# Retention stage of a fused eight-layer kernel: the norm's statistics open VectorE's step, ahead of the rotated queries

## The diff under test

VectorE's part of the norm is cut in two functions. `statistics` (wait for the load of x, BN_STATS, BN_AGGR) now opens the step; the rotated queries follow; `normalize` (wait for the inverse root, `ret_ln_xn`, `ret_xs`) comes after them. No instruction is added or taken away but register instructions for semaphore values, and the programs of the other four engines are as they were.

```diff
                 def step(b, u, ahead=True, front=True, middle=True, tail=True, end=True):
                     nu = 1 - u
+                    if ahead:
+                        statistics(b + 2, u)
                     if front:
                         dve.wait_ge(xT_r, after(b + 2))
                         dve.tensor_tensor(q_parts[:, :, :, :], q_ps[:, :, :, :],
...
                         dve.tensor_tensor(qT[:, :, :], q_parts[:, 0], q_parts[:, 1], ALU.add).then_inc(qT_r, 1)
                     if ahead:
-                        layer_norm(b + 2, u)
+                        normalize(b + 2, u)
...
-                def layer_norm(n, v):
+                def statistics(n, v):
                     dve.wait_ge(x_loaded[v], loads(n, v))
                     ln.statistics(dve, n, x[v][:, :])
+
+                def normalize(n, v):
                     dve.wait_ge(xT_r, after(n))
                     ln.normalize(dve, n, x[v][:, :])
...
-                layer_norm(0, 0)
+                statistics(0, 0)
+                normalize(0, 0)
```

## What the kernel has to compute

```python
def retention_forward(Q, K, V):                    # 16 heads of 16
    q = _xpos(split(Q, HEAD), downscale=False)     # x * cos + rotated(x) * sin
    k = _xpos(split(K, HEAD), downscale=True)
    scores = jnp.einsum('bhsd,bhtd->bhst', q, k) * D[None]    # D: decay mask
    out = jnp.einsum('bhst,bhtd->bhsd', scores, v)
x = x + jnp.tanh(g_xattn[0]) * retention(_layernorm(x), ctx_1024, ctx_1024)
```

## Where the time went without the edit

| | |
|---|---|
| median of 3 runs | 1832.0 us (1828.65 to 1832.22) |
| the profiled execution's own time | 1838.59 us |
| its span, first to last instruction | 1836.4 us |
| TensorE, VectorE, ScalarE, GpSimd busy, share of the span | 78%, 66%, 32%, 20% |
| the first retention instruction of VectorE, and the last | 7.61 us, 136.97 us |

### Profiler output for the unedited kernel

How to read it: one execution, slowest core, us unless ns; L and a number is a source line. 1 busy time by engine, 2 the same in 40 slices (tenths; PEclk the granted TensorE clock), 3 DMA queues, 4 the chain that set the end, 5 groups by cost and what they waited for, 6 DMA issues and landing times. The chain is left out here.

```text
span 1836.4 us, 32252 instructions
## 1 busy us (share of the span) xinstructions
PE 1431.1 (78%) x9741; PEld 1195.3 (65%) x9741; DVE 1202.8 (66%) x3015; ACT 592.9 (32%) x1724; POOL 366.9 (20%) x523
## 2 busy tenths in 40 slices
PE   4767999999999984580623577888789899889998
PEld 2336888888888874470521256666568688778887
DVE  5885667666777764789596857777645366445554
ACT  2331211221221212240210146666523466533232
POOL 4760000000000001100003433444323111122221
PEclk9668999999999996595865569999989899989999
DMA  5541211211211215354526258788512222200000
GB/s 185 178 149 33 58 29 29 57 29 29 57 29 38 49 27 138 102 161 56 126 68 183 88 143 180 177 184 183 119 58 72 68 81 83 60 19 17 23 17 17
DMA packets 194667, 156.14 MB, mean 85 GB/s; under 512 B 18806, under 2 KB 184519, under 8 KB 192296
## 3 DMA queue, kind: packets, MB, share of 16 engines
q1 hardware_dynamic: 163636, 125.26, 27.5%
q10 hardware_dynamic: 30964, 30.08, 5.5%
HBM read 108.47 MB, written 45.76 MB: 84 GB/s over the span
## 5 line engine op out<-in xcount | busy, mean ns | idle before, releaser
L720 DVE TENSOR_TENSOR moa_oe<-moa_mask,moa_ogT 128x1024 fp32r<-128x1024 bf16 x128 | 155.4, 1225 | 36.4 <-PE moa_k_ps L93 33.3
L91 PE MATMUL moa_k_ps<-moa_w_out_hi,moa_oe 128*128 128x256 f32 x512 | 150.4, 294 | 13.6 <-DVE moa_oe L720 13.6
L92 PE MATMUL moa_k_ps<-moa_w_out_lo,moa_oe 128*128 128x256 f32 x512 | 144.1, 282 | 0.0
L93 PE MATMUL moa_k_ps<-moa_w_out_hi,moa_oe 128*128 128x256 f32 x512 | 143.7, 281 | 0.0
L2009 PE MATMUL L_b_ps<-L_v,L_pT 128*128 128x128 f32 x1024 | 131.2, 287 | 1.2 <-issue 1.2
L2009 PEld LDWEIGHTS L_b_ps<-L_v,L_pT 128*128 128x128 f32 x1024 | 124.8, 201 | 6.8 <-issue 6.6
L91 PEld LDWEIGHTS moa_k_ps<-moa_w_out_hi,moa_oe 128*128 128x128 f32 x512 | 97.1, 190 | 22.4 <-issue 16.8
L1666 POOL TENSOR_TENSOR L_att<-L_masked,L_mask_add 128x512 f32<-128x512 f32 x64 | 81.4, 1272 | 151.2 <-DVE L_masked L1738 151.2
L687 DVE COPY_PREDICATED moa_v_sel<-moa_onehot,moa_y_ps 128x512 f32<-128x512 int32 x112 | 82.3, 735 | 35.3 <-DVE moa_v_sel L687 29.7
L1068 PE MATMUL proj_kv_ps<-proj_cT,L_wk 128*128 128x128 f32 x256 | 37.7, 295 | 85.8 <-PEq L1147 64.8
L1999 PE MATMUL L_r_ps<-ident,L_prob 128*128 128x128 f32 x512 | 77.3, 283 | 32.7 <-DVE L_pT L1722 26.1
(11 more groups left out here) (341 smaller groups left out, 3830.5 us busy)
## 6 DMA issues: line engine op xcount, KB each, us to landing
bounce<-L_rel SPq DMA_DIRECT2D x64, 258.0 KB, 4.9
moa_mask<-chosen SPq DMA_DIRECT2D x32, 512.0 KB, 5.9
L_shifted<-bounce SPq DMA_DIRECT2D x64, 256.0 KB, 4.4
L_values<-proj_v ACTq DMA_DIRECT2D x32, 136.0 KB, 2.1
L_v<-L_values SPq DMA_DIRECT2D x32, 136.0 KB, 2.9
ret_staged_values<-in_w_value_dram ACTq DMA_DIRECT2D x8, 512.0 KB, 3.8
ret_staged_outputs<-in_w_out_dram ACTq DMA_DIRECT2D x8, 512.0 KB, 4.0
ret_cT<-in_ctxT_pairs_dram SPq DMA_DIRECT2D x16, 256.0 KB, 2.9
```

The costliest lines, as they stand in the source:

```text
L91: pe.matmul(out, x_hi, w_hi, start=first, stop=False)
L92: pe.matmul(out, x_hi, w_lo, start=False, stop=False)
L93: return pe.matmul(out, x_lo, w_hi, start=False, stop=last)
L720: dve.tensor_tensor(oe[e % 2][:, :, :, :].rearrange("p a m s -> p a (m s)"), mask[:, e, :, :].rearrange("p m s -> p (m s)").unsqueeze(1).t ...
```

## On the chip

Change in run time: -0.55%.

The changed kernel takes 1818.0 us in the median (1816.45 to 1828.2, 10 runs) against 1830.9 us for the kernel before, measured beside it (1828.12 to 1833.0, 10 runs): ratio 0.9945, 95% interval 0.993 to 0.9961, that is 7.1 to 12.8 us faster. (The two medians alone lie 12.9 us apart, at the edge of that interval.) The forecast was 1819.8 us in a range of 1815 to 1834. The time is met; the traces show that the stage gave 7.3 us where the sum said 12.3, so a good part of the agreement is luck.

A forecast was written before the change was run, and what follows sets the result against it. VectorE was taken to bound the stage, held by GpSimd's `ret_k_parts`. Even steps giving 4.45 us and others 7.84 made 12.3, net 12.2, off the 1832.0 us median: 1819.8 us, range 1815 to 1834.

The forecast's parts named there:

- What bounds the stage: VectorE fills each 7.50 us step; the end of GpSimd's `ret_k_parts` sets the 3.16 us from BN_STATS to `ret_sc`.
- The price of a won tie: `ret_qT` starts before `ret_k_parts`, which is then late by 0.27 us in even steps and 0.07 in odd ones.
- The price of a lost tie: Rival, chance 0.14: `ret_k_parts` first in even steps, `ret_sc` at 6.12 us, 1.80 us worse a step; 1833.2 us.
- The sum: Over 13 steps, 5 even ones give 4.45 us and 8 others 7.84, together 12.3; net 12.2 us.
- The step that failed: `ret_qT` starts 1.45 us after BN_STATS in even steps, 0.05 us ahead of `ret_k_parts`.
- The root's hold: Variant: the inverse root locks the ports to its end, `ret_k_parts` loses 0.27 us in all 13 steps; gain 10.7 us.
- All steps lose: Rival, chance 0.06: `ret_qT` starts behind `ret_k_parts` in every step; costs 24.3 us at the most, 1856 us.
- another bound: Rival, chance 0.06: late x or TensorE keeps steps between 6.6 and 7.5 us, time between 1824 and 1832.

The follow-up runs named there:

- e6: Kernel before with one added wait, so that GpSimd starts the key products (`ret_k_parts`) behind `ret_xs`; median 1822.5 us, ratio 0.9983, 13 steps 94.32 us.
- e9: Changed kernel with three one-column VectorE memsets at the head of the stage, outside all steps; median 1812.9 us, ratio 0.993, 13 steps 84.00 us.
- e8: Changed kernel with GpSimd reordered: key products before the root, `ret_kT` and the weight split behind `ret_xs`; median 1809.8 us, ratio 0.9927.
- e5: Kernel before, unchanged, executed once more for a second profile; 1827.0 us in all, 96.87 us for the 13 steps.
- e12: Kernel before with three one-column VectorE memsets at the head of the stage; median 1826.6 us, ratio 0.9996, 13 steps 98.13 us.
- e10: Changed kernel with one VectorE memset at the head of the stage; executed once, 1811.4 us in all, 83.96 us for the 13 steps.
- e11: Changed kernel with two VectorE memsets at the head of the stage; executed once, 1811.1 us in all, 83.97 us for the 13 steps.

## Afterwards

### Why the prediction was right and where it was wrong

**What bounds the stage: right, and now shown.** e6 takes the hold away and leaves the wait; `ret_sc` moves by 0.87 us.

**The price of a won tie: right.** The sum put `ret_k_parts` late by 0.32 less the head start: 0.27 and 0.07. It was 0.27 in step 6 and 0.04 in step 5; in e9, with a head start of 0.14, it is 1.44 - 1.27 = 0.17 where that rule gives 0.18. Steps of 6.61 and 6.41 were forecast, 6.62 and 6.37 found.

**The price of a lost tie: right.** The rival put `ret_sc` at 6.12 us, behind three holds in a row; it is at 6.10.

**The sum: right for won steps, wrong in which are won.** The 13 steps gave 7.26 us of the 12.3. With the two lost steps at 6.61 they would have given 7.26 + 2.66 + 2.67 = 12.6, and e9, which loses none, gave 12.9.

**The step that failed** is the start of `ret_qT` in even steps, 1.45 us. It was built from 0.18 for BN_AGGR to `ret_q_parts` and 0.81 from there, with both register instructions at 0.10. The second is right (0.81 in e9 too); the first costs nothing (+0.55 with and without it), and the delay by the code's place, 0.13 and in the first pass 0.42, was not in the sum. The two errors nearly cancel, 1.49 to 1.50 for 1.45, but the margin was only 0.05, and it is gone. The text gave such an estimate an accuracy of "some 0.05 us" and yet put 0.74 on the win; on its own numbers the tie deserved nearer to even odds. I also took the five even steps as all won or all lost; they split.

**The root's hold** (the variant of 10.7 us): in step 5 `ret_qT` runs from 60.39 at its usual 0.43 while the root is under way (60.13 to 60.68), and `ret_k_parts` loses 0.04, not 0.27. The Trainium skill, page "SBUF — State Buffer", section "Who interferes with whom", lets the first to issue keep the port pair for the whole instruction, which it says of VectorE's modes with two ports. These rows speak against that for a tiny root that is under way; the lost steps agree with it for the large instructions. The root is not free of the conflict either: where `ret_qT` starts first, as in e8, the root takes 0.76.

**All steps lose, or another bound: no.** Odd steps kept their 0.25 us, and no step of the loop waited for x or TensorE.

**The time was met partly by luck.** The medians lie 12.9 us apart and the stage gave 7.3, so 5.6 us of that distance come from elsewhere or from the spread of the runs. The profiled pair shows where such differences can lie: of the 17.8 us between the spans 7.0 are the retention stage (110.56 against 103.53 from the first to the last BN_STATS), and 9.9 are the first attention stage, which the change doesn't touch. The kernel before was 6.2 us faster in that stage in e5, so most of the 9.9 is variation from run to run.

### What to carry to other kernels

Where two engines that hold each other start within a few hundredths of a microsecond, don't forecast a winner: price both outcomes, and give the order a margin that survives a shift of 0.4 us, by an order of the queues if need be (e8). A change that seems to gain nothing in half of its steps may only be losing such a race there; three idle instructions outside the loop, as in e9, are a cheap test for it (a test and no cure: in e12 the same three cost 1.25 us of the stage). Where a hold is removed, look for the next instruction that the same GpSimd work will lie under, as e6 did for `ret_qT`.

### What the runs showed of the hardware

**The place of an instruction in the program costs time.** The same instruction in the same step started 0.13 us later, and 0.42 in the loop's first pass, or not at all, according to what stands ahead of the loop. It is shown that the place decides (e9 to e12); by what rule is open. A fixed count from the head of VectorE's program fits the changed kernel and e12, but e10 and e11 show no delay, and whether it is hidden there behind the wait for BN_STATS no run tells; nor did one look at how instructions reach the engine.

**The largest spread between profiles lies in one stage, and goes with its granted clock.** The first attention stage (from its first BN_STATS to the first one of the low-rank stage behind it) runs the same code in all kernels. Windows view, in this order: before, e5, after, e8:

```profile
1056.32:1337.29 280.97, 220.67 (x1552) 172.65 (x1551) 193.69 (x377) 166.09 (x467) 106.38 (x117) 0.89 0.71 162
```

```profile
1054.01:1328.81 274.80, 217.04 (x1553) 169.46 (x1551) 196.11 (x378) 166.78 (x467) 106.19 (x117) 0.91 0.70 166
```

```profile
1048.63:1319.74 271.11, 213.73 (x1553) 165.95 (x1551) 195.81 (x377) 166.90 (x467) 106.27 (x117) 0.92 0.71 168
```

```profile
1035.45:1302.24 266.79, 209.79 (x1553) 163.86 (x1551) 198.15 (x377) 167.13 (x467) 106.41 (x117) 0.93 0.71 171
```

The mean granted clock goes from 0.89 to 0.93 of 2.4 GHz (a mixture of its levels of 1.2 and 2.4), TensorE's busy time from 220.7 to 209.8 and the stage from 281.0 to 266.8 us, with TensorE doing the same work in it. This is twice the retention stage's gain, so a change of this size is read from its own stage, and the median of many runs only confirms it. The stage took 273.7 to 281.0 us in the four profiles of the kernel before and its variants (before, e5, e6, e12) and 266.8 to 277.0 in the ten of the changed kernel and its variants. Whether the code ahead of the stage moves its clock, these overlapping ranges don't tell.
